# Value products on four 32-column strips of the array instead of two 64-column strips, and the attention output projection as one full product

## What was changed

The value products are cut by head block: 32 products of 32 stationary columns in place of 16 of 64, and each chunk writes its own 32 rows of `pv`, so that the rows of `pv` and `y` are the tile's 128 tokens, and the columns its 128 head features. The transposed `y` then has all head features on its 128 rows, and the output projection is one product of 128 x 128 x 128 in place of eight of 64 x 32 x 128. The weights `wo` and what they are made of shrink from two 128-column planes to one, `mix_out` from four DVE instructions to two, and the counts of `wo_ok` and `wor_ok` from two to one. No wait is added, and PE's stages keep their order.

```diff
--- before.py
+++ after.py
@@ -153,9 +153,9 @@
         wp = sb("wp", [P, PF])
         tab = sb("tab", [P, TPS, 2, RF])
         gn = sb("gn", [P, 2, QF // 2])
-        wos, wop = sb("wos", [P, 2, DIM]), sb("wop", [P, 2, DIM])
-        mixs, mixp = sb("mixs", [P, 2]), sb("mixp", [P, 2])
-        wor, wo = sb("wor", [P, 2, DIM]), sb("wo", [P, 2, DIM])
+        wos, wop = sb("wos", [P, DIM]), sb("wop", [P, DIM])
+        mixs, mixp = sb("mixs", [P, 1]), sb("mixp", [P, 1])
+        wor, wo = sb("wor", [P, DIM]), sb("wo", [P, DIM])
         wr = sb("wr", [P, EXP])
         wgu = sb("wgu", [P, EXP, 2 * FF])
         wdn = sb("wdn", [P, EXP, 2, DIM])
@@ -567,32 +567,26 @@
                 pe.wait_ge(exp_ok, 2 * t + 2)
                 pe.wait_ge(v_in, (t // TPS + 1) * KV * 16)
                 wait(pe, y_ok, t)
-                for pair, two in ((pair, two) for pair in range(J // 2) for two in range(CH // 2)):
-                    for half in range(2):
-                        for c in (2 * two, 2 * two + 1):
-                            first = t % TPS == 0 and c == 0
-                            if half == 1 and first:
-                                continue
-                            if half == 0:
-                                values = vext[:, t % 8, c, :]
-                            else:
-                                values = vext[:, t % 8, c - 1, :] if c else vext[:, t % 8 - 1, CH - 1, :]
-                            at, row, col = half * P + pair * 2 * WIN, c % 2 * 2 * WIN, (c // 2 * 2 + pair) * VX
-                            last = nc.tensor.matmul(pv[row:row + 2 * WIN, col:col + VX],
-                                                    pT[:, t % 4, c, at:at + 2 * WIN], values,
-                                                    start=(half == 0), stop=(half == 1 or first),
-                                                    tile_position=(0, row))
+                for j, half in ((j, half) for j in range(J) for half in range(2)):
+                    for c in range(CH):
+                        first = t % TPS == 0 and c == 0
+                        if half == 1 and first:
+                            continue
+                        if half == 0:
+                            values = vext[:, t % 8, c, :]
+                        else:
+                            values = vext[:, t % 8, c - 1, :] if c else vext[:, t % 8 - 1, CH - 1, :]
+                        at, row, col = half * P + j * WIN, c * WIN, j * VX
+                        last = nc.tensor.matmul(pv[row:row + WIN, col:col + VX],
+                                                pT[:, t % 4, c, at:at + WIN], values,
+                                                start=(half == 0), stop=(half == 1 or first),
+                                                tile_position=(0, row), skip_group_check=True)
                 last.then_inc(pv_done, 1)
 
             def project_out(s):
 
-                for odd in range(2):
-                    for c in range(CH):
-                        rows, at = slice(c // 2 * 2 * WIN, (c // 2 + 1) * 2 * WIN), P + (c % 2 * 2 + odd) * WIN
-                        last = nc.tensor.matmul(pm[c * WIN:(c + 1) * WIN, 0:DIM], xyT[rows, s % 2, at:at + WIN],
-                                                wo[rows, odd, :], start=(odd == 0), stop=(odd == 1),
-                                                tile_position=(c // 2 * 2 * WIN, c * WIN), skip_group_check=True)
-                last.then_inc(wo_done, 1)
+                nc.tensor.matmul(pm[:, 0:DIM], xyT[:, s % 2, P:2 * P], wo[:, :], start=True, stop=True,
+                                 skip_group_check=True).then_inc(wo_done, 1)
 
             def rank(q):
                 pe.wait_ge(both_ok, q + 1)
@@ -700,7 +694,7 @@
                     pe.wait_ge(selr_ok, 1)
                 if s == L_PV:
                     pe.wait_ge(c_out, len(for_out) * 16)
-                    pe.wait_ge(wo_ok, 2)
+                    pe.wait_ge(wo_ok, 1)
                 if s == L_RT:
                     pe.wait_ge(c_route, len(for_route) * 16)
                 if s == S_MOE - 1:
@@ -783,13 +777,10 @@
             def mix_out():
 
                 dve.wait_ge(c_out, len(for_out) * 16)
-                for n in range(2):
-                    nc.vector.tensor_scalar(wor[:, n, :], wop[:, n, :], mixp[:, n:n + 1], None, ALU.mult)\
-                      .then_inc(wor_ok, 1)
-                dve.wait_ge(wor_ok, 2)
-                for n in range(2):
-                    nc.vector.scalar_tensor_tensor(out=wo[:, n, :], in0=wos[:, n, :], scalar=mixs[:, n:n + 1],
-                                                   in1=wor[:, n, :], op0=ALU.mult, op1=ALU.add).then_inc(wo_ok, 1)
+                nc.vector.tensor_scalar(wor[:, :], wop[:, :], mixp[:, 0:1], None, ALU.mult).then_inc(wor_ok, 1)
+                dve.wait_ge(wor_ok, 1)
+                nc.vector.scalar_tensor_tensor(out=wo[:, :], in0=wos[:, :], scalar=mixs[:, 0:1],
+                                               in1=wor[:, :], op0=ALU.mult, op1=ALU.add).then_inc(wo_ok, 1)
 
             def first_base():
                 dve.wait_ge(c_route, len(for_route) * 16)
@@ -1384,18 +1375,14 @@
     hq = np.repeat(np.array(heads), HD)
     low, high = (np.concatenate([wq[half[n]], wk[khalf[n]]]) for n in range(2))
 
-    def paired(rows):
-
-        rows = rows.reshape(J // 2, 2, KF, -1).transpose(0, 2, 1, 3).reshape(P // 2, 2, -1)
-        return np.tile(rows, (2, 1, 1))
     gains = np.repeat(a["L0_attn_q_gain"][np.array(heads)], HD // 2)
     return {
         "x": a["L0_attn_x"].reshape(TOK, DIM),
         "w_proj": np.concatenate([low, high, wv]).T,
         "gain": np.broadcast_to(gains, (P, 2, QF // 2)),
-        "wo_self": paired(wo.T[qrow]), "wo_pair": paired(wo.T[partner]),
-        "mix_self": paired(mix[hq // 2, hq % 2, hq % 2])[:, :, 0],
-        "mix_pair": paired(mix[hq // 2, 1 - hq % 2, hq % 2])[:, :, 0],
+        "wo_self": wo.T[qrow], "wo_pair": wo.T[partner],
+        "mix_self": mix[hq // 2, hq % 2, hq % 2][:, None],
+        "mix_pair": mix[hq // 2, 1 - hq % 2, hq % 2][:, None],
         "w_router": a["L0_ffn_router_w"].T,
         "w_gu": np.concatenate([a["L0_ffn_w_gate"], a["L0_ffn_w_up"]], axis=1).transpose(2, 0, 1),
         "w_dn": a["L0_ffn_w_down"].reshape(EXP, DIM, 2, P).transpose(3, 0, 2, 1),
```

## What the kernel has to compute

```python
x = x + attention(layernorm(x))   # 16 heads of 8, 4 key/value heads, window of 32 keys
x = x + experts(layernorm(x))     # 8 experts of 256, the two best ones per token

# attention, the part that the change touches
att = softmax(mask(q @ k.T / sqrt(8)))                   # sliding window: keys t-31 .. t
y   = att @ v                                            # per head
y   = einsum('bpitd,poi->bpotd', pairs_of_heads(y), pair_mix)
out = y @ Wo.T
```

## The kernel as it stood

| | |
|---|---|
| median of three timed runs | 566.21 us (562.92 to 570.49) |
| span of the profiled execution | 673.3 us |
| mean granted TensorE clock | 0.918 of full speed |
| PE, DVE, ACT, POOL busy | 82%, 63%, 55%, 51% |
| PE instructions | 7519 loads and 7519 matmuls |
| L581 records | 1984, 76.3 us busy, 230 ns each |
| L592 records | 1024, 43.1 us busy, 282 ns each |

### One profiled run, no edit

How to read it: one execution, slowest core, us unless ns; L and a number is a source line. 1 busy time by engine, 2 the same in 40 slices (tenths; PEclk the granted TensorE clock), 3 DMA queues, 4 the chain that set the end, 5 groups by cost and what they waited for, 6 DMA issues and landing times.

```text
span 673.3 us, 23426 instructions
## 1 busy us (share of the span) xinstructions
PE 550.8 (82%) x7519; PEld 473.6 (70%) x7519; DVE 424.6 (63%) x1700; ACT 370.5 (55%) x1170; POOL 345.8 (51%) x536
## 2 busy tenths in 40 slices
PE   3899999999999999987657669888887878887860
PEld 1578887777878777875537569777787778776850
DVE  5788898898989988883554226355444454544452
ACT  4467776666757766651246437455554555554530
POOL 3333346667776666763343381435455444556355
PEclk9999999999999999995756779899899899999895
DMA  7333333233332222222111223334444443443333
GB/s 215 67 72 74 71 81 96 65 82 82 69 72 46 53 45 53 53 48 62 33 54 44 65 67 96 99 114 135 115 120 126 111 123 102 126 122 107 103 107 82
DMA packets 126310, 58.20 MB, mean 86 GB/s; under 512 B 54000, under 2 KB 121712, under 8 KB 126192
## 3 DMA queue, kind: packets, MB, share of 16 engines
q1 hardware_dynamic: 117424, 39.03, 23.3%
q0 software_dynamic: 8192, 16.79, 8.6%
q10 hardware_dynamic: 576, 0.88, 0.4%
HBM read 28.15 MB, written 24.58 MB: 78 GB/s over the span
## 4 chain that ended last, share of the span: by engine, by line
PE 69%; another core or an unknown queue 9%; issue 8%; ACT 5%; DMA 3%; DVE 2%; POOL 2%; SPq 1%; ACTq 1%; POOLq 0%; DVEq 0%
PE chb L727 16%; PE pv L581 7%; PE chb L639 6%; PE pm L592 5%; PE pp L752 5%; PE pp L661 5%; PE pv L752 4%; PE chb L630 4%; PE chb L626 3%; PE tp L744 2%; PE tp L684 2%; POOL ga L1368 2%; PE tp L554 2%; PE tp L560 2%
## 5 line engine op out<-in xcount | busy, mean ns | idle before, releaser
L1368 POOL DMA_INDIRECT ga<-expert_out,row_all x128 | 122.3, 955 | 137.1 <-DVE yb L1257 83.9
L1297 POOL DMA_INDIRECT expert_in<-xn,slot_r x128 | 126.9, 992 | 121.5 <-DVE slot_r L921 96.5
L727 PE MATMUL chb<-xbT,wcur 128*128 128x128 f32 x1144 | 162.4, 288 | 0.0
L727 PEld LDWEIGHTS chb<-xbT,wcur 128*128 128x128 f32 x1144 | 150.6, 205 | 0.0
L1250 DVE TENSOR_TENSOR hT<-sil,chb 128x256 f32<-128x256 f32 x143 | 60.1, 420 | 114.2 <-ACT sil L507 86.3
L507 ACT ACTIVATE sil<-chb 128x256 f32<-128x256 f32 x143 | 54.9, 384 | 124.2 <-PE chb L727 57.2
L417 ACT ACTIVATE pT<-chb 128x512 f32<-128x512 f32 x128 | 77.1, 602 | 69.8 <-PE chb L639 59.5
L938 DVE TENSOR_REDUCE mx<-chb 128x8 f32<-128x512 f32 x128 | 86.7, 685 | 18.0 <-PE chb L639 13.9
L524 ACT COPY wcur<-wgu 128x512 f32 x143 | 89.9, 629 | 5.6 <-issue 5.3
L744 PE MATMUL tp<-ident,xb 128*128 128x128 f32 x143 | 42.5, 297 | 48.9 <-issue 38.6
L581 PEld LDWEIGHTS pv<-vext,pT 128*64 128x64 f32 x1984 | 68.1, 140 | 13.8 <-issue 13.3
(11 more groups left out here) (140 smaller groups left out, 1051.1 us busy)
## 6 DMA issues: line engine op xcount, KB each, us to landing
xb<-expert_in SPq DMA_DIRECT2D x143, 64.0 KB
expert_out<-yb SPq DMA_DIRECT2D x71, 128.0 KB
xa<-x SPq DMA_DIRECT2D x16, 256.0 KB
out<-oo SPq DMA_DIRECT2D x31, 128.0 KB
qk<-qk SPq DMA_DIRECT2D x64, 48.0 KB
wgu<-w_gu SPq DMA_DIRECT2D x16, 128.0 KB
expert_in<-xn,slot_r POOLq DMA_INDIRECT x128
ga<-expert_out,row_all POOLq DMA_INDIRECT x128
```

Of the source, the lines that this page charges most:

```text
L727: last = nc.tensor.matmul(chb[:, b % 4, n * P:(n + 1) * P], wcur[:, b % 3, n * P:(n + 1) * P], xbT[:, b % 4, :], start=True, stop=True)
L1297: nc.gpsimd.indirect_dma_start(xs_dram, bass.IndirectOffsetOnAxis(ap=slot_r[:, q % 4, 2 * v + k:2 * v + k + 1], axis=0), xn2[:, t % 16, :] ...
L1368: nc.gpsimd.indirect_dma_start(ga[:, q % 2 * TPS + v, j, :], None, ys_dram[0:min(blocks, LIVE) * P, :], bass.IndirectOffsetOnAxis(ap=row_a ...
```

## On the chip

Change in run time: -1.4%.

The changed kernel takes 556.12 us in the median of four runs (551.4 to 558.97), the kernel before 564.71 (562.92 to 570.49) beside it. The ratio is 0.986, with a 95% interval of 0.9825 to 0.9895: about 8 us faster. The forecast was 20 us less, 546 us. Its direction holds, and so do its terms for PE's own work; its step from PE's work to the time of the stages does not.

What follows compares the result with a forecast made beforehand. PE was taken to pace the attention stage at 4.33 us a step, with DVE the next floor at 4.13. Savings of 2.9, 2.7, 1.0, 9.0, 1.5 and 3.0 us, together 20.1, took 566.2 to 546 us; range 528 to 567.

Steps and rivals of the forecast that it cites:

- PE's bound: Attention stage before the change: PE's own work paces it, 4.33 us a step without idle time.
- Four strips at once: Value products: four column strips work together, 16 rounds of 35 ns, 0.69 us in all, 0.37 us less a step.
- the issue rival: Value products cost issue time per record, whatever they load; above 20 ns PE's step grows; 588 to 613 us; 12%.
- the rival of two strips at a time: Value products: only two strips advance together, 32 rounds, 1.25 us; PE's step loses only 0.13 us; 558 us; 12%.
- Projection: Output projection as one product takes 0.25 us instead of 0.57: 0.32 us less of PE a step.
- DVE becomes the pace: Attention stage after the change: PE's step falls to 3.64 us, below DVE's 4.13, so DVE paces it.
- the first failed step: Forty full steps: each goes from PE's pace to DVE's busy time, 4.13 us a step, saving 9.0 us.
- The early steps: Attention steps before the forty full ones: savings of 2.9, 2.7 and 1.0 us in groups of six, four and four.
- "no gain" rival: Shifted keys' transfer takes the place, 16 times late by 0.7 us: 557 us, up to 566 with the copy exposed; 10%.
- A sign of being wrong that came: Forecast is wrong if the granted clock falls in the attention stage, as it did before only beyond 300 us.
- The late steps: Last four attention steps, at half clock at first: about 1 us each for two, 0.5 for two, 3.0 us.
- The sum: All stage terms together: 20.1 us off the timed 566.2 us, giving 546 us.

Runs made afterwards that it cites:

- e1: The kernel before, unchanged, run again for a second profile: 563.57 us, profiled span 561.8 us.
- e14: e10 with the 24 expert weight loads issued from step 34 on instead of from step 10: 537.91 us, ratio 0.9559.
- e2: The kernel before with DVE's row maxima taken over each chunk's own 32 keys only, half the columns: 561.54 us, ratio 0.9977.
- e3: The changed kernel with DVE's row maxima taken over each chunk's own 32 keys only, half the columns: 547.42 us, ratio 0.9687.
- e9: The changed kernel with values stored one step earlier and their four reloads split into two pairs, one step apart: 554.02 us, ratio 0.9808.
- e10: e9 plus DVE's row maxima over each chunk's own 32 keys only: 541.09 us, ratio 0.9576.
- e5: The changed kernel with the values stored and reloaded one step earlier on SP's queue, behind that step's key transfers: 559.56 us, ratio 0.9925.
- e6: The changed kernel with the four value reloads issued on ACT's queue instead of SP's, at the same step: 555.83 us, ratio 0.986.
- e12: e10 with PE's scores that only the maxima read cut to a chunk's own keys, 128 moving columns instead of 256: 540.65 us.
- e7: The kernel before with the values stored and reloaded one step earlier on SP's queue: 562.17 us, ratio 0.9955.
- e11: The kernel before with the output projection as one 128x128x128 product, old value products kept; computes another attention branch: 556.61 us, ratio 0.989.

## Review

### Why the forecast was right in kind and wrong in size

- **PE's bound, right.** PE filled 165.59 of 165.76 us in e1.
- **Four strips at once, right.** 64 records take 0.75 us from first start to next group: 11.7 ns a record, where the issue rival needed over 20 and the rival of two strips at a time 1.25 us in all. The Trainium skill ("TensorE: Matmul & The Clock Gate", "Wait — 56ns, not 53.3ns?") gives about 25 ns as the least distance between starts; across four column strips this trace goes to less than half of it, and the measurement decides. Forecast 0.37 us less a step, measured 0.31 in the step shown first and 1.06 - 0.70 = 0.36 in the quiet step of e14; in undisturbed groups the starts span 572 ns, 16 rounds of the forecast's 35 ns.
- **Projection, right.** Forecast 0.32 us less, measured 0.28 in the step shown first and 0.79 - 0.44 = 0.35 in the quiet one. PE's own step, forecast 3.64 us, is 3.57. Two readings under these terms were a little off without moving them by more than 0.02 us: loads of 128 columns last 185 ns in the earlier trace rows, not 187, and (326 - 269)/64 is 0.89 ns a column, not 0.85.
- **DVE becomes the pace, right,** shown by e2 against e3 and by e9 against e10. **What a step takes then was mis-sized: the first failed step.** The sum took DVE's busy time, 4.13 us a step, for the time of a step, and put every other wait at nothing. DVE's busy time was right (155.23/38 = 4.09), but the stage ran at 161.06/38 = 4.24 us, and in e9 without the reload's wait at 4.23. From PE's 4.36 that leaves 0.12 us a step, 4.7 us in 38 steps, where the forecast's terms for these steps (37 of the forty and one of the four from 281 us) make 8.7. Of the 4.0 us that are missing, 2.9 are the one step of 7.03 us, with its wait for the reload and its half clock. The rest is DVE's own bubbles: it waits for its inputs (`qk` from POOL ten times, 2.1 us, `rec` and `mx` once each) and between instructions. In e9, at full clock, waits for the keys and the maxima take the place of the long step.
- **The early steps: the second failed term.** The 17 value steps before that stage were to give 2.9 + 2.7 + 1.0 and three of the forty, 7.3 us; they gave 1.6 + 1.9. DVE was busy for 81 and 89% of these stretches, not full, and the holes went to the reload of the values and to the keys. This is the "no gain" rival in a changed form: its 557 us is the time that came. It named the keys' transfer and put 16 late arrivals of 0.7 us on it, one in each sequence; what was late in nearly each sequence was the values' reload. The view that the earlier trace rows is cut from had a sign of it:

```profile
PE pv L581 <- issue: 1.0, 2, 0.5
```

  Otherwise it was covered, by a step that is now shorter. e5, e6 and e9 show how reload and keys change places; e14 may show the weights' share.
- **A sign of being wrong that came.** The prediction said that it would be wrong if the granted clock fell in the attention stage. It did, at 182 and at 267 us, each time behind a wait for the reload of over 1.6 us, and the sum had nothing for it.
- **The late steps, wrong.** 3.0 us were counted on four steps at half clock, and 1.1 on the three before them. The half clock came from the disturbed profile; in e1 the last four steps are as long as in the trace after (3.94 or 3.96, 3.92, 3.02, 2.79 us), waiting for DVE's `y`. The stretch from the 64th input tile on is 1.8 us longer than before; its step at half clock, 6.5 us in place of 4.2, is more than that. Taking a stage's clock from an execution 107 us above the median was the mistake, for this term as for no other.
- **The sum.** 7.3 + 8.7 + 4.1 = 20.1 forecast, 3.5 + 4.7 - 1.8 + 1.2 (before the 6th tile and behind the last attention step) = 7.6 measured.

What was tried and what not: the pace of DVE, the reload and the weights were each moved, the keys only with them. No run holds the clock at full while the waits stay, so the shares of a wait and of the half clock behind it are read from the traces alone. That the scatters cause the long value groups, and that these are why e12 gained nothing in its 38 steps, is argued only, and POOL's own pace stands beside it. The mean group is 659 ns in the trace after and 768 in e10, where the undisturbed mix of 572 and 530 makes 562: 0.10 and 0.21 us a step. In the changed kernel DVE's pace covers most of that.

### What to carry to other kernels

When the pacing engine is relieved, the next floor is the next engine's busy time plus its own bubbles (here about 3 to 4%), and every DMA that was covered by the old step has to be counted against the new one, queue by queue, also those that nothing waits for today. Three waits of PE of 1.6 to 2.4 us made their steps some 0.7 to 1.5 us longer than the wait itself, an estimate from the lengths of these steps and of quiet ones: half clock followed. Take stage terms only from an execution whose time is near the median. Two cuts on the same engine don't add up when either one alone reaches the next floor.

### What the hardware showed that was not expected

- 64 load and 64 matmul records of 32 stationary and 36 moving columns start within 572 ns, 9 ns a pair, when nothing disturbs them.
- Mostly after some 40 of the 64, such a group can stop, mostly for 0.1 to 0.4 us at a time, without a wait on a semaphore; 256 of the 295 long groups had an indirect DMA being issued on POOL. Groups of half as many records do not in e1, e2, e7 and e11.
- Four reloads in small rows (16 KB each) hold SP's queue for 2.1 to 3.8 us; two in a row take 1.1 to 1.2 in the part of e9 shown.
- After waits of PE of 1.62 and 1.71 us in the trace after and of 2.38 us in e9, the granted clock goes from 1.00 to 0.50, the level of 1.2 GHz, for 3.4 us (e9: 6.8, from the end of the wait on), although PE is busy again. In e14's 12 early steps, without such a wait, it is 1.00, and in e9's the mean is 0.93. A wait of 1.99 us in e9, which ends at 47.8 us, has no such fall behind it.
